# A mixture-of-experts kernel: the gate and up product waits for its own low part alone, and the down low part gets a semaphore of its own

## The chip, the cores and the metric
The kernel runs on 1 core of one Trainium2 chip. The time is the device time of one execution in microseconds (us); lower is better. TensorE is called PE here, VectorE DVE, ScalarE ACT, GpSimd POOL and SyncE SP, as in the profile.

## The reference, cut to what matters
Two layers run one after the other on 1,024 tokens of width 512 (two sequences of 512). Each is a cross attention and a mixture of experts, both behind a layer norm and added to x. The change touches the two mixtures of experts alone:

```
# first layer: 8 experts, 2 a token, inner width 256
h0 = ragged_dot(sorted_x, wi_0, group_sizes)
h1 = ragged_dot(sorted_x, wi_1, group_sizes)
out = ragged_dot(silu(h0) * h1, wo, group_sizes)      # then weighted and summed for each token
...
# second layer: 32 experts, 8 a token, inner width 192
g = silu(einsum('th,ehi->eti', xt, w_gate))
u = einsum('th,ehi->eti', xt, w_up)
y = einsum('eti,eih->eth', g * u, w_down)
out = einsum('eth,te->th', y, full_w)                 # full_w is 0 but for a token's 8 experts
```

## The kernel before, in words
The program is written engine by engine: each engine has its own function, its instructions run in the order in which they are written, and semaphores join the engines. Each value of 32 bits that goes into a matmul is split into a high and a low half of 16 bits, and a product is three passes (high by high, high by low, low by high; `three`, L191).

A mixture of experts is an object of the class `Experts`, made twice: `exp0` for the first layer (the first expert stage, about 275 to 408 us of the span) and `exp1` for the second (the second expert stage, about 588 to 942 us). The tokens are listed by expert, each expert's list is cut into tiles of 128 tokens, and a loop runs over these tiles, four in one turn: 20 tiles for 8 experts in the first stage and 80 for 32 in the second. How many tiles an expert has is known only at run time, from a table in SBUF. So each engine asks at each tile whether the expert changes, and splits new weights if it does.

What the engines do for tile t, in the order of the code:

- POOL (`pool_quad`): gathers the rows of tile t+5 (L1464) and adds the result of tile t-2 to x in DRAM (L1474, a scatter-add). There are two accumulators in DRAM, `acc_d[0]` and `acc_d[1]`, used in turn; a scatter-add waits for the one before it on its accumulator to have landed (the semaphore `scat`). Rows gathered have 4 buffers, results 4 too, two of each in `mid` and two in the arena of `xT`.
- PE (`pe_quad`): transposes the rows of tile t+1 (`turn_rows`, L1258), makes the gate and up product of tile t (`gate_up`, 12 matmuls at L191), transposes h of tile t-1 (`turn_h`, L1273) and makes the down product of tile t-2 (`down`, L1285).
- ACT (`act_quad`): moves the transposed rows of tile t+1 (L1321), silu of tile t (L1327), moves the transposed h of tile t-1 (L1332), moves the result of tile t-2 (L1341), and where tile t+3 begins an expert, copies the high halves of its weights, gate and up (L1161) and then down (L1165).
- DVE (`dve_quad`): prepares the row numbers, makes h of tile t (L1399), splits it into halves (the last of these is L1417 in the second stage), and where tile t+2 begins an expert, takes the low halves of its weights (`split_lo`): gate and up at L1170, then down at L1172. Only after that comes h of tile t+1.
- SP (`sp`): loads the weights of the experts into a ring of raw buffers, 2 in the first stage and 4 in the second. It reloads a buffer when its expert has been split (L1140), in the first stage also only when the load before has landed (L1143).

One semaphore, `w_lo`, counts the experts whose low halves are ready. It is raised by the second of the two instructions of `split_lo`, L1172. Two engines wait for it: PE in `gate_up` (L1262) before the gate and up product of the expert's tiles, and SP before the reload. `down` has no wait for weights of its own: it needs h of its tile, which DVE makes after `split_lo` in its own order.

Of the kernel before, what the change touches and what calls it, by code (L numbers as in the profile page):

```python
# [6 lines left out]
ALU = mybir.AluOpType  # L7
# [14 lines left out]
def program(nc, x_in, ctx_in, ctx_turned, mask_in, wq, wk, wv, wo, g0_in, wi0, wi1, wo0, g1_in, wg1, wu1, wd1, out):  # L22
# [15 lines left out]
    with ctx:  # L38
        def sem(name):
            return ctx.enter_context(nc.semaphore(name))  # L40
# [71 lines left out]
        def bank(b, n=1):  # L112
            return pst[:, 512 * b:512 * (b + n)]
# [72 lines left out]
        def three(pe, dst, parts, stationary, moving):  # L186

            k, last = 0, None
            for c in parts:
                for a, b in PASSES:  # L190
                    last = nc.tensor.matmul(dst, stationary(a, c), moving(b, c), start=(k == 0),  # L191
                                            stop=(k == 3 * len(parts) - 1))
                    k += 1
            return last
# [146 lines left out]
        def pool_prep(pool):  # L341
# [27 lines left out]
            for k in range(NCT):  # L369
# [5 lines left out]
                nc.gpsimd.tensor_tensor(ctxN[:, 1, k, :], craw[k % 4], ctxN[:, 0, k, :], ALU.subtract).then_inc(ctx_lo, 1)  # L375

        def sp_prep(sp):
            xt = x_in.rearrange("b (t p) d -> p (b t) d", p=P)
            ct = ctx_in.rearrange("b (t p) d -> p (b t) d", p=P)
# [3 lines left out]
            for i in range(NT):  # L383
                sp.dma_start(x_sb[:, i, :], xt[:, i, :]).then_inc(x_in_s[i], 16)
            exp0.blank_sp(sp)
            sp.dma_start(g0r, g0_in.rearrange("(c p) e -> p c e", p=P)).then_inc(g_in_s, 16)
            sp.dma_start(g1r[:], g1_in).then_inc(g_in_s, 16)
# [15 lines left out]
            for k in range(NCT - 4):  # L403
                sp.wait_ge(ctx_lo, k + 1)
                cload(k + 4)
                if k < NCT - NTS:
                    sp.wait_ge(t_lo_s, k + 1)
                    tload(k + NTS)
                if k == 8:
                    sp.wait_ge(zero_s, 1)  # L410
                    exp0.zero_sp(sp, acc_d)
# [394 lines left out]
        class Experts:  # L806
# [20 lines left out]
            def __init__(self, name, wg, wu, wd, router, K, before, group, before_tiles):  # L827
# [80 lines left out]
                self.w_in = [sem(f"{name}_weights_loaded_{i}") for i in range(R // 2)]  # L908
                self.w_there = sem(f"{name}_weights_there") if R == 4 else self.w_in[0]
                self.w_hi = sem(f"{name}_weight_high_parts")  # L910
                self.w_lo = sem(f"{name}_weight_low_parts")
                self.blank_s = sem(f"{name}_blank_table_ready")
                self.wrow_in = sem(f"{name}_router_weights_stored")
                self.listed = [sem(f"{name}_tokens_listed_{i}") for i in range(2)]
# [217 lines left out]
            def sp(self, sp):  # L1132

                R = self.R
                if R == 4:
                    self.landed(sp, R - 2, R // 2)
                with sp.Fori(1, self.E // R) as it:
                    for s in range(R):
                        e = R * it + s
                        sp.wait_ge(self.w_lo, e - R + 1)  # L1140
                        sp.sem_inc(go_sp, 1)
                        if R == 2:
                            sp.wait_ge(self.w_in[0], 16 * self.NLD * e)  # L1143
                            sp.sem_inc(go_sp, 1)
                        self.load(sp, e, s)
                        if R == 4:
                            self.landed(sp, s + 1, 2 * it + (s + 1) // 2)
                if R == 4:
                    self.landed(sp, 1, self.E // 2)
# [17 lines left out]
            def split_lo(self, dve, e):  # L1167
                r, s = e % self.R, e % 4
                dve.wait_ge(self.w_hi, 2 * e + 1)
                nc.vector.tensor_tensor(self.gu[:, s, 1, :, :], self.gur[:, r, :, :], self.gu[:, s, 0, :, :], ALU.subtract)  # L1170
                dve.wait_ge(self.w_hi, 2 * e + 2)
                nc.vector.tensor_tensor(self.d[:, s, 1, :, :], self.dr[:, r, :, :], self.d[:, s, 0, :, :], ALU.subtract).then_inc(self.w_lo, 1)  # L1172

            def experts(self, eng, it, first, n):

# [83 lines left out]
                last.then_inc(self.x_full, 1)  # L1259

            def gate_up(self, pe, t, p, e):
                pe.wait_ge(self.w_lo, e + 1)  # L1262
                pe.wait_ge(self.xgt_s, t + 1 + self.CR)
                pe.wait_ge(self.h_s, t - 1 + self.CR)
                s = e % 4
                three(pe, bank(p)[:, 0:2 * self.I], range(ND), lambda h, d: self.xgT[p][:, h, d, :],
                      lambda h, d: self.gu[:, s, h, d, :]).then_inc(self.gu_full, 1)
# [392 lines left out]
```

## Time and profile before
| | before |
|---|---|
| time, median of 3 runs | 956.7 us (955.2 to 958.67) |
| the profiled execution's own time | 963.59 us |
| its span, first to last instruction | 961.8 us |
| mean granted TensorE clock | 0.927 |
| PE busy | 776.8 us (81%) |
| PE weight loads busy | 433.3 us (45%) |
| DVE busy | 535.9 us (56%) |
| ACT busy | 517.3 us (54%) |
| POOL busy | 455.7 us (47%) |
| HBM | 157 GB/s over the span |

The time is that of a run without the profiler; everything else is from one execution taken by the hardware profiler. Busy shares are averages over stages with different limits. "Idle before" is the time that an engine stood still just before an instruction, and the arrow names what ended it.

### The profile page before, as it was taken

What the parts mean: (1) busy time and instruction counts of PE and PEld (TensorE: products, weight loads), DVE (VectorE), ACT (ScalarE), POOL (GpSimd) and SP (SyncE); (2) the same over time, 40 slices, a digit from 0 to 9 for tenths busy, and PEclk for the clock granted to TensorE, in tenths of its full rate; (3) what the DMA queues carried; (4) which work ended last, traced back from release to release, by engine and by line L of the source; (5) the groups of instructions that cost most, each with busy time, mean ns of one, the idle gap of its engine ahead of it and who ended that gap; (6) DMA issues with size and microseconds to landing.
All of it is one profiled execution on the core that took longest, in us unless ns stands there. A gap on an engine that the chain in (4) does not pass through costs nothing.

```text
span 961.8 us, 19102 instructions
## 1 busy us (share of the span) xinstructions
PE 776.8 (81%) x5216; PEld 433.3 (45%) x5217; DVE 535.9 (56%) x1504; ACT 517.3 (54%) x782; POOL 455.7 (47%) x373
## 2 busy tenths in 40 slices
PE   3999999999838989367699715989889889898880
PEld 2444455554424545134355303555555555555540
DVE  5553445565453555165688541674675764566642
ACT  6533244544445765223555423777687777677650
POOL 3882000000142667420067774566776766667760
PEclk9999999999958999779799856999999999999995
DMA  8562200100045797791111105799899999999778
GB/s 281 179 217 94 66 33 23 35 23 34 29 132 152 191 250 140 175 324 65 44 46 47 46 15 156 193 280 257 219 257 285 259 258 229 245 240 237 143 135 284
DMA packets 108780, 151.89 MB, mean 158 GB/s; under 512 B 18464, under 2 KB 59680, under 8 KB 108736
## 3 DMA queue, kind: packets, MB, share of 16 engines
q1 hardware_dynamic: 80000, 93.49, 29.9%
q0 software_dynamic: 26144, 57.65, 28.1%
q8 instruction: 24, 0.39, 0.2%
q10 hardware_dynamic: 2592, 0.19, 0.2%
q14 instruction: 20, 0.16, 0.1%
HBM read 108.43 MB, written 42.86 MB: 157 GB/s over the span
## 4 chain that ended last, share of the span: by engine, by line
PE 48%; DMA 12%; issue 12%; DVE 12%; ACT 6%; DVEq 3%; ACTq 3%; POOL 2%; SPq 2%; POOLq 0%
PE pst L191 39%; DMA x_rows<-xT,row_no 4%; PE pst L1285 4%; DVE big L1172 3%; DMA big<-in_L_ffn_wo_dram 2%; PE pst L506 2%; DMA mid<-moe_normalised_rows,row_no 2%; POOL moe_tokens_of_experts L1013 2%; ACT mid L1321 1%; ACTq L1184 1%; DVE mid L1399 1%; DMA big<-x_rows 1%; ACT big L1165 1%; PE pst L1258 1%; DVEq L1177 1%
## 5 line engine op out<-in xcount | busy, mean ns | idle before, releaser
L191 PE MATMUL pst<-big,mid 128*128 (+1 forms) x1392 | 273.0, 347 | 39.7 <-DVE big L1172 24.0
L1013 POOL DMA_INDIRECT moe_tokens_of_experts<-token_no,small x80 | 84.6, 1057 | 274.0 <-DVE small L1066 253.9
L191 PEld LDWEIGHTS pst<-big,mid 128*128 128x128 f16 x1392 | 133.1, 98 | 146.5 <-issue 55.0
L1285 PE MATMUL pst<-big,mid 128*128 x520 | 129.9, 383 | 1.9 <-ACT mid L1332 1.4
L1321 ACT ACTIVATE mid<-pst 128x1024 f16<-128x1024 f16 x102 | 104.4, 1024 | 41.4 <-PE pst L1258 40.0
L1474 POOL DMA_INDIRECT x_rows<-mid,row_no x50 | 93.7, 1874 | 50.7 <-DMA x_rows<-xT,row_no 19.8
L1474 POOL DMA_INDIRECT x_rows<-xT,row_no x50 | 90.6, 1812 | 55.3 <-DMA x_rows<-mid,row_no 17.3
L1399 DVE SCALAR_TENSOR_TENSOR mid<-pst,small,mid 128x192 f32<-128x192 f32 (+1 forms) x100 | 42.7, 427 | 120.3 <-ACT mid L1327 120.2
L191 PE MATMUL pst<-ctxN,mid 128*128 128x512 f16 x384 | 91.8, 399 | 3.2 <-ACT mid L632 3.2
L1464 POOL DMA_INDIRECT xT<-moe_normalised_rows,row_no x54 | 59.6, 1104 | 37.4 <-issue 15.3
L1170 DVE TENSOR_TENSOR big<-big (+2 forms) x40 | 74.6, 1865 | 3.8 <-issue 0.2
L1161 ACT ACTIVATE big<-big (+2 forms) x40 | 62.8, 1570 | 24.9 <-issue 17.6
L1464 POOL DMA_INDIRECT mid<-moe_normalised_rows,row_no x56 | 59.8, 1068 | 34.4 <-issue 24.0
L1327 ACT ACTIVATE mid<-pst 128x192 f32<-128x192 f32 (+1 forms) x100 | 33.9, 339 | 66.0 <-PE pst L191 66.0
L1285 PEld LDWEIGHTS pst<-big,mid 128*128 128x128 f16 x520 | 47.2, 99 | 41.4 <-issue 4.1
L191 PEld LDWEIGHTS pst<-ctxN,mid 128*128 128x128 f16 x384 | 38.9, 102 | 51.5 <-issue 11.6
L1332 ACT ACTIVATE mid<-pst 128x384 f16<-128x384 f16 (+1 forms) x100 | 50.9, 509 | 0.6 <-PE pst L1273 0.6
L1172 DVE TENSOR_TENSOR big<-big (+1 forms) x40 | 48.8, 1220 | 0.0
L191 PE MATMUL pst<-ctxT,xT 128*128 128x512 f16 x192 | 46.6, 397 | 1.4 <-DVE xT L453 1.4
L191 PE MATMUL pst<-ctxT,big 128*128 128x512 f16 x192 | 42.7, 379 | 1.4 <-DVE big L337 1.4
L1165 ACT ACTIVATE big<-big (+1 forms) x40 | 41.7, 1043 | 2.7 <-issue 1.8
L1341 ACT ACTIVATE xT<-pst 128x512 f32<-128x512 f32 x50 | 30.1, 602 | 22.5 <-PE pst L1285 19.1
(212 smaller groups left out, 1214.5 us busy)
## 6 DMA issues: line engine op xcount, KB each, us to landing
big<-in_L_ffn_w_gate_dram SPq DMA_DIRECT2D x32, 384.0 KB
big<-in_L_ffn_w_up_dram SPq DMA_DIRECT2D x32, 384.0 KB
big<-in_L_ffn_wi_dram SPq DMA_DIRECT2D x16, 512.0 KB
big<-in_L_ffn_w_down_dram SPq DMA_DIRECT2D x32, 256.0 KB
big<-in_L_ffn_w_down_dram SPq DMA_DIRECT2D x64, 128.0 KB
moe_normalised_rows<-xn SPq DMA_DIRECT2D x18, 256.0 KB, 2.0
mid<-in_ctx_dram SPq DMA_DIRECT2D x16, 256.0 KB, 3.9
big<-in_ctx_turned_dram SPq DMA_DIRECT2D x16, 256.0 KB, 4.6
```

What stands on the lines that cost most here:

```text
L191: last = nc.tensor.matmul(dst, stationary(a, c), moving(b, c), start=(k == 0), stop=(k == 3 * len(parts) - 1))
L1013: nc.gpsimd.indirect_dma_start(out=self.tab_d[:, :], out_offset=bass.IndirectOffsetOnAxis(ap=self.addr[j % 2][:, k:k + 1], axis=0), in_=to ...
L1161: nc.scalar.activation(self.gu[:, s, 0, :, :], self.gur[:, r, :, :], ACT.Copy).then_inc(self.w_hi, 1)
L1165: nc.scalar.activation(self.d[:, s, 0, :, :], self.dr[:, r, :, :], ACT.Copy).then_inc(self.w_hi, 1)
L1170: nc.vector.tensor_tensor(self.gu[:, s, 1, :, :], self.gur[:, r, :, :], self.gu[:, s, 0, :, :], ALU.subtract)
L1172: nc.vector.tensor_tensor(self.d[:, s, 1, :, :], self.dr[:, r, :, :], self.d[:, s, 0, :, :], ALU.subtract).then_inc(self.w_lo, 1)
L1285: last = nc.tensor.matmul(bank(6 + p), hT[:, k, :], self.d[:, s, h, c, :], start=(q == 0), stop=(q == len(seq) - 1))
L1321: nc.scalar.activation(self.xgT[p], bank16(2 + p).rearrange("p (h d t) -> p h d t", h=2, d=ND), ACT.Copy).then_inc(self.xgt_s, 1)
L1332: nc.scalar.activation(self.hT[p][:, 0:self.NTR, :], bank16(4)[:, 0:self.NTR * P].rearrange("p (c t) -> p c t", t=P), ACT.Copy).then_inc(s ...
L1399: nc.vector.scalar_tensor_tensor(self.h[p], bank(p)[:, self.I:2 * self.I], self.wc[p], self.sil[p], ALU.mult, ALU.mult).then_inc(self.h_s, 1)
L1464: nc.gpsimd.indirect_dma_start(out=self.xg[g].bitcast(U32), out_offset=None, in_=self.rows_d[:, :], in_offset=bass.IndirectOffsetOnAxis(ap ...
L1474: nc.gpsimd.indirect_dma_start(out=acc_d[p][:, :], out_offset=bass.IndirectOffsetOnAxis(ap=self.si[g], axis=0), in_=self.y[g], in_offset=N ...
```

## The change
`w_lo` becomes two semaphores. `wgu_lo` is raised by the gate and up split (L1170) and is what `gate_up` on PE waits for. `wd_lo` is raised by the down split (L1172) and is what SP's reload waits for. The counts are the same, one an expert. No instruction is added or moved on any engine; two semaphores are (one for each stage), and one increment an expert.

```diff
-                self.w_lo = sem(f"{name}_weight_low_parts")
+                self.wgu_lo = sem(f"{name}_gate_up_low_part")
+                self.wd_lo = sem(f"{name}_down_low_part")
...
                         e = R * it + s
-                        sp.wait_ge(self.w_lo, e - R + 1)
+                        sp.wait_ge(self.wd_lo, e - R + 1)
                         sp.sem_inc(go_sp, 1)
...
             def split_lo(self, dve, e):
                 r, s = e % self.R, e % 4
                 dve.wait_ge(self.w_hi, 2 * e + 1)
-                nc.vector.tensor_tensor(self.gu[:, s, 1, :, :], self.gur[:, r, :, :], self.gu[:, s, 0, :, :], ALU.subtract)
+                nc.vector.tensor_tensor(self.gu[:, s, 1, :, :], self.gur[:, r, :, :], self.gu[:, s, 0, :, :], ALU.subtract).then_inc(self.wgu_lo, 1)
                 dve.wait_ge(self.w_hi, 2 * e + 2)
-                nc.vector.tensor_tensor(self.d[:, s, 1, :, :], self.dr[:, r, :, :], self.d[:, s, 0, :, :], ALU.subtract).then_inc(self.w_lo, 1)
+                nc.vector.tensor_tensor(self.d[:, s, 1, :, :], self.dr[:, r, :, :], self.d[:, s, 0, :, :], ALU.subtract).then_inc(self.wd_lo, 1)
...
             def gate_up(self, pe, t, p, e):
-                pe.wait_ge(self.w_lo, e + 1)
+                pe.wait_ge(self.wgu_lo, e + 1)
```

## Rows read from the trace of the kernel before
**Rows 1.** Busy time by stretch: stretch, its length, engines, granted clock, DMA share, GB/s.
```profile
588.00:640.00 52.00, 44.20 (x339) 27.78 (x338) 27.45 (x95) 36.63 (x54) 29.57 (x24) 0.96 0.77 208
640.00:880.00 240.00, 213.84 (x1584) 129.12 (x1583) 154.23 (x498) 177.31 (x274) 163.28 (x112) 1.00 0.95 250
880.00:930.00 50.00, 44.48 (x334) 27.18 (x335) 28.15 (x107) 32.98 (x54) 36.31 (x27) 1.00 0.80 156
```
**Rows 2.** Waits of PE, 275 to 408 us: total us, times, longest us.
```profile
PE pst L191 <- DVE big L1172: 4.9, 6, 1.8
```
**Rows 3.** Waits of PE, 588 to 640 us.
```profile
PE pst L191 <- DVE big L1172: 2.4, 3, 1.0
```
**Rows 4.** Waits of PE, 640 to 880 us.
```profile
PE pst L191 <- DVE big L1172: 13.6, 18, 1.0
...
PE pst L1258 <- DMA xT<-moe_normalised_rows,row_no: 2.4, 3, 1.1
PE pst L1258 <- DMA mid<-moe_normalised_rows,row_no: 1.8, 1, 1.8
```
**Rows 5.** Waits of PE, 880 to 930 us: all that there are.
```profile
PE pst L191 <- DVE big L1172: 3.2, 4, 1.0
PE pst L191 <- ACT mid L1321: 2.0, 3, 1.0
PE pst L1258 <- issue: 0.6, 2, 0.3
```
**Rows 6.** Timeline, 785 to 795 us: start, length, engine, line, [idle before <-releaser].
```profile
788.30 1.76 DVE L1170 TENSOR_TENSOR big<-big  x1
...
789.98 1.22 DVE L1172 TENSOR_TENSOR big<-big  x1
...
791.30 0.41 DVE L1399 SCALAR_TENSOR_TENSOR mid<-pst,small,mid 128x192 f32<-128x192 f32 x1
...
791.59 2.12 PE L191 MATMUL pst<-big,mid 128*128 x12 [0.87 <-DVE big L1172]
...
792.31 0.22 DVE L1417 TENSOR_TENSOR mid<-mid 128x64 f16<-128x64 f32 x1
...
793.55 0.33 PE L1273 MATMUL pst<-id,mid 128*128 128x128 f16 x3
```
**Rows 7.** Waits of SP's queue, 640 to 880 us.
```profile
SPq L1141 <- DVE big L1172: 157.7, 23, 14.0
```
**Rows 8.** The chain that ended last, 328 to 356 us: start, length, what.
```profile
332.05 8.86 DMA big<-in_L_ffn_wo_dram
...
342.34 10.89 DMA big<-in_L_ffn_wo_dram
```
**Rows 9.** Timeline of the first expert stage, at three changes of expert.
```profile
297.65 2.29 DVE L1170 TENSOR_TENSOR big<-big  x1 [0.18 <-issue]
...
301.27 2.76 PE L191 MATMUL pst<-big,mid 128*128 x12 [1.83 <-DVE big L1172]
...
316.28 2.76 PE L191 MATMUL pst<-big,mid 128*128 x12 [0.53 <-DVE big L1172]
...
363.54 1.91 ACT L1161 ACTIVATE big<-big  x1 [1.13 <-DMA big<-in_L_ffn_wo_dram]
...
372.82 2.76 PE L191 MATMUL pst<-big,mid 128*128 x12 [0.59 <-DVE big L1172]
```
**Rows 10.** The chain that ended last, 808 to 822 us.
```profile
810.10 8.79 DMA x_rows<-xT,row_no
```
**Rows 11.** Timeline of POOL, 819 to 822 us.
```profile
819.78 2.61 POOL L1474 DMA_INDIRECT x_rows<-mid,row_no  x1 [3.55 <-DMA x_rows<-xT,row_no]
```
**Rows 12.** POOL's scatter-adds, 640 to 880 us: count, busy us, mean ns, idle before us.
```profile
L1474 POOL DMA_INDIRECT x_rows<-mid,row_no x28 | 51.1, 1826 | 28.7 <-DMA x_rows<-xT,row_no 15.0 <-DVE row_no L1394 5.8 <-issue 4.2
L1474 POOL DMA_INDIRECT x_rows<-xT,row_no x28 | 49.4, 1763 | 30.3 <-DMA x_rows<-mid,row_no 11.6 <-PE pst L1258 4.9 <-DVE row_no L1382 4.3
```
**Rows 13.** The chain that ended last, 930 to 945 us.
```profile
936.74 4.73 DMA x_rows<-xT,row_no
```

## The prediction
> **What bounds the kernel now.** I read the page first, then the time by stretch, then who waits for whom on PE, then a timeline of one change of expert, and last the chain that ended last together with GpSimd's queue. The page says that PE is the busiest engine; the stretches [rows 1] say why that is not enough. From 640 to 880 us, 240 us of the second expert stage, PE is busy 213.8 us, and the 16 DMA engines are busy 0.95 of the time at 250 GB/s. Before and after it (588 to 640, 880 to 930) the DMA share is 0.77 and 0.80. So there are two candidates for the bound in the long middle, and PE alone at both ends. The change acts on one wait of PE: the first matmul of the gate and up product (L191) held by DVE's L1172. It costs 4.9 us in 6 waits in the first expert stage [rows 2], and in the second 2.4 us in 3 waits up to 640, 13.6 us in 18 from 640 to 880, 3.2 us in 4 after that [rows 3 to 5]: 24.1 us in 31 waits. This is all that the change can touch directly.
>
> **One change of expert** [rows 6]. The order of the code is: DVE finishes h of a tile, then splits the weights of the expert two tiles ahead (L1170 gate and up, L1172 down), then makes h of the next tile. In the rows, L1170 ends at 788.30 + 1.76 = 790.06, L1172 at 789.98 + 1.22 = 791.20, and PE starts the product at 791.59, 0.39 us after that, having been idle for 0.87 us. It was therefore free at 790.72.
>
> *What is removed.* With the new wait the earliest start is 790.06 + 0.39 = 790.45. That is before PE is free, so the whole 0.87 us goes. In general a wait shrinks by up to 791.20 - 790.06 = 1.14 us; only the longest of the 31, 1.83 us [rows 2], is longer than that, and 0.7 us of it stays.
>
> *What is late next.* After the product PE transposes h of the tile before (L1273), and that h is made behind L1172, which does not move: L1399 starts at 791.30 and the last part of h (L1417) ends at 792.31 + 0.22 = 792.53. PE's transpose stood at 793.55. Moved forward by 0.87 it would stand at 792.68, behind 792.53. So this next wait is just covered; with a lag of some tenths it takes back at most 0.2 us from the longest waits (1.0 us [rows 4]). I cost it at nothing; if the cover is gone, 31 times 0.2 is 6 us.
>
> *What is added.* L1170 now raises a semaphore, as L1172 does already. L1172 starts 0.08 us before L1170 ends, without a semaphore between them; bounds from the same rows are 0 and that overlap, 0.08 x 40 = 3 us over all 40 experts if it were lost. I take 0, because DVE's next instruction has nothing to wait for. The reload on SP waits for the same instruction as before under another name; SP waits for it in all 23 loads of the middle [rows 7], so a load starts earlier exactly when L1172 runs earlier. No instruction changes place on any engine, and none is added.
>
> **First expert stage.** Two weight buffers there, so a load waits for the split two experts back and for the load before it. The chain shows two such loads end to end, 332.05 + 8.86 and 342.34 + 10.89 us [rows 8]: what PE gains between them is lost waiting for weights, what it gains before them starts them earlier. Before them stand the wait of 1.83 us, of which 1.14 goes (L1170 ends at 297.65 + 2.29 = 299.94; PE started at 301.27), and one of 0.53 us [rows 9]. Then ACT waits 1.13 us for the last expert's weights at 363.54, which swallows the wait just before it; the last expert's own, 0.59 us at 372.82, comes after all loads. Kept: 1.14 + 0.53 + 0.59 = **2.3 us** of 4.9.
>
> **Second stage, 588 to 640.** DMA share 0.77, nothing else full: I keep the 2.4 us [rows 3], **2.4 us**.
>
> **Second stage, 640 to 880.** Here GpSimd issues a gather and a scatter-add for each tile, in one queue. A scatter-add waits for the one before it on the same accumulator to land. In the chain one is issued at 810.10 and lands 8.79 us later, at 818.89; the next one of that accumulator starts at 819.78 after an idle 3.55 us [rows 10, 11]. Over the stretch GpSimd is busy 163.3 us of 240, and its 56 scatter-adds stand behind 28.7 + 30.3 = 59.0 us of idle time [rows 12]: 222 of 240 us are its own work or those waits. 56 tiles in 240 us is 4.29 us a tile; the pair of scatter-adds above, 9.68 us for two tiles, is 4.84. PE is already waiting for gathers, 2.4 + 1.8 us in 4 waits [rows 4], which says that it has caught up with GpSimd in places. A PE that is faster by 13.6 us meets these waits more often. Bounds: 0, if GpSimd's queue sets the pace throughout; and 240 x (1 - 0.95) = 12 us, if the DMA engines fill up entirely. I take **0**, because the rows next to the question are those 222 us, with only 18 us of play, and nothing in the change shortens a landing. The stretch keeps its length and starts 2.4 us earlier.
>
> **Second stage, after 880.** The weights are all in, DMA share 0.80, PE waits for no gather any more [rows 5], and the last scatter-add of the chain takes 4.73 us, not 8.79 [rows 13]. PE leads again, so its 4 waits go: **3.2 us**.
>
> Sum: 2.3 + 2.4 + 0 + 3.2 = 7.9 us. The profiled execution took 963.59 us with a span of 961.8; it would take 955.7. The three timed runs have their median at 956.7, 0.7% below the profiled one; 956.7 - 7.9 gives **948.8 us**, 0.8% less.
>
> The Trainium skill has a rule that would count differently: its page Perfetto Trace Analysis, section Identifying the Most-Contended Engine, wants DMA judged by HBM utilization and not by occupancy, which it calls misleading with 16 engines, and it puts 100% at 358 GB/s. By that 250 GB/s is 70%, the DMA engines would have room, and the middle's 13.6 us would be kept too; by the row's 0.95 [rows 1] they have none.
>
> **Rivals.**
> 1. *PE leads all the way.* The landings are slow only because GpSimd can take its time, and it speeds up when PE does. For it: PE's waits for gathers are only 4.2 us in 240, and weights never hold ACT there. Against it: the 59.0 us. Then all is kept but the 0.7 us of the longest wait and the 1.9 us that the loads of the first stage swallow: 24.1 - 2.6 = 21.5 us, 935.2 us. Anything over 12 us of gain counts here. Chance 0.14.
> 2. *Nothing that can be measured.* Either the wait for h (L1273) takes the place of the one removed, or GpSimd still trails PE after 880 and the 3.2 + 2.4 us are lost too. Then the first stage alone gains, 2.3 us, 954.4 us. For it: the queue is GpSimd's own at 880 as well. Against: h is ready 0.15 us before it is wanted, and landings get short at the end. Chance 0.17.
> 3. *Slower.* PE and with it L1172 run earlier at first, SP's loads start earlier, and more scatter-adds meet a load. One that does takes 8.79 us instead of 4.73; two accumulators share the delay, so each costs about 2.0 us of GpSimd's queue. From 4 more of them the 7.9 us are gone, with 8 more the time is 956.7 - 7.9 + 16 = 965 us. Against: at 0.95 hardly any scatter-add in the middle goes without a load beside it now. Chance 0.05.
>
> **How the numbers follow.** My forecast, a gain of 3 to 12 us, has 0.64. A measurement of this kernel can tell about 0.3%, 2.9 us, from no change. Faster: 0.64 + 0.14 = 0.78; same: 0.17; slower: 0.05. The range goes from nearly the whole of rival 1 (938, a gain of 18.7) to 956 (0.7 left), which leaves out some 0.05 below and 0.13 above. The likeliest case's own range is 944.7 to 953.7.
>
> **What would show it.** PE's waits on the down split are gone and at most about 2 us remain on L1170. The end of the first expert stage comes 2.3 us earlier against the span's start. From 640 to 880 as many tiles pass as before, while PE's waits for gathers grow from 4.2 us to about 15. After 880 the four waits are gone and the last product ends about 8 us earlier. I am wrong if GpSimd's idle time before scatter-adds falls well below 59 us in the middle (rival 1), if PE's waits on the last part of h reach several us (rival 2), or if the landings grow (rival 3).

## The result, and the profile after

| | before | changed |
|---|---|---|
| time, median of 12 runs | 959.35 us (955.2 to 964.09) | 955.78 us (951.64 to 958.48) |
| ratio | | 0.9957, 95% interval 0.9937 to 0.9977 |
| profiled execution, its span | 963.59, 961.8 us | 952.63, 950.8 us |

The change makes the kernel 0.43% faster, 4.1 us (2.2 to 6.0 by the interval). Forecast were 7.9 us and a time of 948.8 us. Of the 7.0 us between 948.8 and 955.78, 2.65 are the base (its median is 959.35 over 12 runs, where the three runs shown gave 956.7), and the rest is a gain about half as large as the sum. The two profiled executions differ by 11.0 us, much more than the medians: the one of before lies at the slow end of its runs and the one of the changed kernel at the quick end. So single profiles are read below for who waits for whom, and lengths are compared over several of them.

Lines after the first edited one have moved by one (L1172 is now L1173, L1474 is L1475). Time by stretch of the changed kernel, cut at the same places of the program as [rows 1] to within a tile:

```profile
586.00:635.00 49.00, 44.65 (x328) 27.21 (x329) 28.64 (x97) 38.10 (x55) 26.78 (x22) 0.97 0.79 216
635.00:875.00 240.00, 215.90 (x1592) 128.59 (x1591) 155.60 (x505) 178.66 (x274) 166.13 (x113) 1.00 0.97 253
875.00:920.00 45.00, 41.85 (x315) 25.42 (x314) 26.34 (x97) 31.64 (x52) 33.49 (x26) 1.00 0.83 148
```

In the long middle PE passes 1592 matmuls in 240 us, where it passed 1584. What it waits for there (us in total, times, longest):

```profile
PE pst L1259 <- DMA mid<-moe_normalised_rows,row_no: 10.7, 9, 1.9
PE pst L1259 <- DMA xT<-moe_normalised_rows,row_no: 6.0, 8, 1.4
PE pst L191 <- ACT mid L1322: 3.2, 7, 0.7
PE pst L1259 <- issue: 3.0, 6, 1.0
PE pst L1274 <- DVE mid L1418: 0.6, 2, 0.3
```

The 13.6 us of [rows 4] are gone, and the waits for gathers have grown from 4.2 to 16.7 us. GpSimd's scatter-adds in the same stretch stand behind 33.4 + 23.4 = 56.8 us of idle time, against 59.0 [rows 12]:

```profile
L1475 POOL DMA_INDIRECT x_rows<-xT,row_no x28 | 51.6, 1843 | 33.4 <-DMA x_rows<-mid,row_no 19.6 <-DVE row_no L1395 7.0 <-issue 4.0
L1475 POOL DMA_INDIRECT x_rows<-mid,row_no x28 | 47.6, 1701 | 23.4 <-DMA x_rows<-xT,row_no 12.1 <-issue 5.6 <-ACT xT L1342 3.0
```

After 875 us the four waits of [rows 5] are gone too, and waits on "issue" have come instead, 1.8 us where there were 0.6:

```profile
PE pst L1259 <- issue: 1.8, 2, 1.0
PE pst L191 <- ACT mid L1322: 1.2, 2, 0.6
PE pst L1274 <- DVE mid L1418: 0.2, 1, 0.2
```

In the first stage one wait for the split is left, the longest, and it has the predicted length; the wait for ACT's move of the rows has grown from 2.7 to 4.7 us:

```profile
PE pst L191 <- ACT mid L1322: 4.7, 4, 1.7
...
PE pst L191 <- DVE big L1171: 0.7, 1, 0.7
```

### The profile page after: what moved, and what is told of

Its sections match the earlier page's. It is cut to its first block, busy times and chain, and to the rows that moved or that the text cites. A ratio compares the mean times of both kernels' runs of the same rounds, so it can differ in the third digit from the quotient of the medians.

```text
span 950.8 us, 19102 instructions
## 1 busy us (share of the span) xinstructions
PE 774.2 (81%) x5216; PEld 432.0 (45%) x5217; DVE 537.1 (56%) x1504; ACT 518.8 (55%) x782; POOL 454.9 (48%) x373
## 4 chain that ended last, share of the span: by engine, by line
PE 47%; DMA 23%; issue 9%; DVE 8%; ACT 5%; POOL 3%; SPq 2%; DVEq 1%; ACTq 1%; POOLq 0%
PE pst L191 38%; DMA x_rows<-mid,row_no 8%; DMA x_rows<-xT,row_no 6%; PE pst L1286 3%; DMA big<-in_L_ffn_wo_dram 3%; DMA mid<-moe_normalised_rows,row_no 3%; PE pst L506 2%; POOL moe_tokens_of_experts L1014 2%; PE pst L1259 1%; DMA big<-x_rows 1%; DVE big L1173 1%; PE pst L973 1%; POOL x_rows L1475 1%; SPq L1529 1%; DMA xT<-moe_normalised_rows,row_no 1%
## 5 line engine op out<-in xcount | busy, mean ns | idle before, releaser
L1475 POOL DMA_INDIRECT x_rows<-xT,row_no x50 | 91.8, 1837 | 54.9 <-DMA x_rows<-mid,row_no 24.3
L1475 POOL DMA_INDIRECT x_rows<-mid,row_no x50 | 89.4, 1788 | 44.2 <-DMA x_rows<-xT,row_no 17.0
L191 PE MATMUL pst<-ctxN,mid 128*128 128x512 f16 x384 | 89.5, 392 | 3.2 <-ACT mid L632 3.2
L1465 POOL DMA_INDIRECT xT<-moe_normalised_rows,row_no x54 | 60.8, 1126 | 35.5 <-issue 14.4
L1465 POOL DMA_INDIRECT mid<-moe_normalised_rows,row_no x56 | 61.1, 1091 | 32.5 <-issue 21.1
L1328 ACT ACTIVATE mid<-pst 128x192 f32<-128x192 f32 (+1 forms) x100 | 33.8, 338 | 50.7 <-PE pst L191 50.7
L1173 DVE TENSOR_TENSOR big<-big (+1 forms) x40 | 48.7, 1218 | 0.0
L1259 PE MATMUL pst<-id,mid 128*128 128x128 f16 x416 | 32.4, 221 | 20.0 <-DMA mid<-moe_normalised_rows,row_no 14.4
```

The lines of the kernel that those rows point to most:

```text
L1259: last = nc.tensor.transpose(bank16(2 + g % 2)[:, c * P:(c + 1) * P], self.xg[g][:, c * P:(c + 1) * P], id16[:])
L1465: nc.gpsimd.indirect_dma_start(out=self.xg[g].bitcast(U32), out_offset=None, in_=self.rows_d[:, :], in_offset=bass.IndirectOffsetOnAxis(ap ...
L1475: nc.gpsimd.indirect_dma_start(out=acc_d[p][:, :], out_offset=bass.IndirectOffsetOnAxis(ap=self.si[g], axis=0), in_=self.y[g], in_offset=N ...
```

## The experiments

Theories at the start: the recorded sum; *Q*, GpSimd's queue, held by scatter-adds that land one after the other on two accumulators, swallows the gain; *D*, the DMA engines are full; *P*, PE's own next wait swallows it. *T* was formed after the second series. "Base" below is b16.

All lengths in this table run between the starts of the first matmuls of gate and up products, each from one trace: the first stage from tile 1 to tile 19, the second from tile 0 to 12, 12 to 69 and 69 to 79. "Turn" is PE's idle time ahead of the transposes that open a round of four tiles (ahead of the product for ll), summed over 19 rounds of the second stage. A gather that comes late at that place is counted with it: 6.4 of the 12.0 us of the changed kernel, 1.8 of the 3.5 of before, 5.1 of the 20.3 of a16, 6.6 of the 18.3 of dl_a.

| kernel | ratio to before (interval) | first | 0-12 | 12-69 | 69-79 | turn |
|---|---|---|---|---|---|---|
| before | 1 | 90.5 | 50.6 | 241.1 | 42.8 | 3.5 |
| changed | 0.9957 (0.9937-0.9977) | 87.5 | 48.5 | 239.9 | 40.8 | 12.0 |
| b16 | 1.0031 (1.0007-1.0056) | 91.4 | 50.6 | 241.0 | 42.8 | 11.8 |
| a16 | 0.9962 (0.9945-0.9979) | 88.1 | 49.8 | 241.2 | 42.4 | 20.3 |
| s1only | 1.0020 (0.9999-1.0042) | 90.8 | 50.7 | 243.2 | 43.8 | |
| s2only | 1.0008 (0.9987-1.0029) | 90.6 | 49.3 | 238.6 | 41.3 | |
| nr_b | 1.0016 (0.9996-1.0036) | 91.2 | 50.5 | 238.7 | 42.8 | 8.8 |
| nr_a | 0.9902 (0.9873-0.9930) | 87.6 | 49.6 | 233.8 | 41.5 | 18.6 |
| acc4_b | 1.0056 (1.0034-1.0079) | 88.9 | 50.5 | 239.5 | 43.1 | 9.8 |
| acc4_a | 1.0005 (0.9982-1.0028) | 91.0 | 48.1 | 234.4 | 41.4 | 17.7 |
| ll_b | 1.0033 (1.0012-1.0054) | 91.4 | 51.5 | 240.4 | 42.8 | 12.9 |
| ll_a | 1.0032 (1.0010-1.0055) | 88.9 | 50.0 | 240.8 | 41.6 | 21.4 |
| dl_a | 0.9991 (0.9963-1.0019) | 89.1 | 49.2 | 243.7 | 40.3 | 18.3 |
| lldl_a | 1.0013 (0.9986-1.0040) | 90.4 | 49.8 | 244.6 | 40.2 | 21.1 |
| nr_un_b | 1.0101 (1.0072-1.0130) | 91.2 | 55.5 | 246.0 | 42.5 | 16.8 |
| nr_un_a | 1.0001 (0.9983-1.0020) | 87.7 | 54.6 | 240.7 | 40.2 | 20.9 |
| nr_dl_a | 0.9868 (0.9838-0.9898) | 88.6 | 49.0 | 231.7 | 40.7 | 13.4 |
| un_a | 1.0039 (1.0018-1.0060) | 90.3 | 55.5 | 245.3 | 40.0 | 22.5 |
| nr_sl_a | 0.9846 (0.9801-0.9892) | 88.6 | 49.0 | 231.2 | 40.9 | 2.9 |
| sl_a | 0.9940 (0.9916-0.9964) | 87.8 | 49.4 | 237.8 | 40.7 | 3.8 |

### The change by stage

All experiments hold the row of expert numbers in 16-bit integers:

```diff
-                self.etab = carve(mid, 10368, NE, I32)[0:1, :]
+                self.etab = carve(mid, 10368, NE, U16)[0:1, :]
```

b16 is before and a16 the changed kernel with that line. s1only has the change in the first stage alone (s2only, with the condition the other way round, in the second); `low` is the gate and up split, and `self.paired` is true for the second stage:

```diff
...
+                if not self.paired:
+                    low.then_inc(self.wgu_lo, 1)
...
-                pe.wait_ge(self.wgu_lo, e + 1)
+                pe.wait_ge(self.wgu_lo if not self.paired else self.wd_lo, e + 1)
```

> The kernel before, with one line altered in all four kernels of this series: the row of expert numbers is held in 16-bit integers instead of 32-bit ones; no instruction is added and none changes place. Every theory: the same time as the kernel before (ratio 0.998 to 1.002). It is the base for the next three, and gives a second profile of the kernel before.

> The changed kernel on the 16-bit row of expert numbers. The whole change: 0.43% less than the kernel before (0.9957, interval 0.9937 to 0.9977) was measured for it once. If the recorded sum is right except for scatter in that measurement, 7.9 us, 0.9918; if the sum of what the two stages keep is smaller, 0.9957 again. Waits of PE for DVE's low parts: about 25 us in the base, at most 2 us here.

> The change in the first expert stage alone (two buffers of weights); in the second stage PE waits for the down low part as before. Theory A, the recorded sum: 2.3 us, ratio 0.9976. Theory B, the loads of the first stage swallow nothing and all 4.9 - 0.7 us are kept: 4.2 us, 0.9956, and then the second stage gives nothing at all. Theory C, the weight loads swallow all: 1.000.

> The change in the second expert stage alone. Theory A, the recorded sum: 2.4 us before 640 us and 3.2 us after 880 us are kept, 5.6 us, ratio 0.9942. Theory B, GpSimd's queue sets the pace of the whole second stage, ends included: 0, ratio 1.000, and the whole gain is the first stage's. Theory C, between: what is measured of the whole change, 4.1 us, less 2.3 us of the first stage, 1.8 us, 0.998: one end is kept, the other is not.

The base was not neutral: 1.0031. A likely reason stands in the rows of the line that loads expert numbers into registers (duration min/median/max in ns; PEldq is PE's sequencer), of before and then of b16, from 640 to 880 us:

```profile
L1177 PEldq TENSOR_LOAD <-mid x15: 814/824/1069, 641.4 to 878.9; - x15
```
```profile
L1178 PEldq TENSOR_LOAD <-mid x15: 1458/1502/2110, 640.2 to 877.5; - x15
```

The load of six numbers takes 1.50 us from the 16-bit row and 0.82 from the 32-bit row. That this costs the 3 us is argued: in the traces the second stage of b16 is no longer than that of before (334.3 and 334.5 us). ACT's load of the same row grows too, from 0.55 to 1.12 us. So the 16-bit series makes the turns of PE's and ACT's loops longer than they are in the pair under study, and its sizes are not carried over without saying so.

Against b16 the whole change gives 0.9962/1.0031, 6.6 us less; the second stage alone 0.9977, 2.2 us; the first alone 0.9989, 1.1 us. The half-widths of two intervals taken together make each of these uncertain by some 3 us, so all three theories on the split stay possible by time; theory B of s1only (the first stage gives everything) has least for it. By the traces both stages give: about 3 us in the first (90.8 to 87.8 over b16, before, s2only against a16 and changed; s1only's trace, 90.8, shows no gain), and in the second 50.6 to 49.2, 241.8 to 239.9 and 43.1 to 41.5 (three traces on each side).

### Without the reloads of weights

In the second stage the loop over experts loads nothing any more:

```diff
...
-                        self.load(sp, e, s)
+                        if R == 2:
+                            self.load(sp, e, s)
+                        else:
+                            sp.sem_inc(self.w_there, 1)
```

> The kernel before without the 28 reloads of weights in the second stage (experts 4 to 31 are computed with the weights of the first four; every split, product, gather and scatter-add stays). From the first to the last gate and up product the second stage takes 334.4 us in the base. If DMA traffic or the slow landings beside it set its pace, it gets shorter here, to PE's own pace: 334.4 us less the 9 us or so of waits for gathers and rows and a part of the issue waits, about 320 us, with all of PE's waits for the down split (17.6 to 19.2 us in the base) still there or more. If PE's own chain sets the pace, it stays within 3 us of 334.

> The changed kernel without the reloads of the second stage, to be held against its pair without the change. Theory Q or D (scatter-adds land slowly beside weight loads, or the DMA engines are full): with the loads gone, the change brings nearly the whole of what PE waited for, the second stage is 14 to 19 us shorter than that of its pair (in the kernels with loads 1 to 5 us). Theory P (PE's next wait, for h or for ACT's rows, takes the place of the one removed): still 1 to 5 us, and PE's waits on the last part of h or on ACT's move of the rows grow by 10 us or more against the pair.

The second stage of nr_b takes 332.0 us, within 3 us of the 334.3 of its base: without the change PE's own chain sets the pace there, not the loads. The second stage of nr_a is 7.1 us shorter than that of nr_b (332.0 to 324.9), and the timed difference for both stages is 0.9902/1.0016, 11 us. That is between the theories: more than with the loads, and not half of what PE waited for. Waits of PE in the second stage, 590 to 935 us, of nr_b:

```profile
PE pst L192 <- DVE big L1173: 16.6, 20, 1.2
PE pst L192 <- ACT mid L1322: 8.1, 12, 1.1
PE pst L1259 <- issue: 7.4, 14, 0.8
```

and of nr_a:

```profile
PE pst L1260 <- issue: 15.3, 15, 1.4
PE pst L192 <- ACT mid L1323: 8.3, 16, 0.8
PE pst L1260 <- ACT mid L1323: 3.3, 3, 1.4
```

16.6 us are removed, and 7.9 us of "issue" ahead of the transposes come in their place. All of it stands at one place of the program, the first transposes of a round of four tiles ("turn" in the table, 8.8 to 18.6). One such turn in nr_b, the last part of h and what PE does after it:

```profile
689.72 0.22 DVE L1418 TENSOR_TENSOR mid<-mid 128x64 f16<-128x64 f32 x1
...
691.13 1.24 PE L1286 MATMUL pst<-big,mid 128*128 x5
...
692.89 0.62 PE L1259 MATMUL pst<-id,mid 128*128 128x128 f16 x8 [0.52 <-issue]
```

and in nr_a:

```profile
682.13 0.22 DVE L1419 TENSOR_TENSOR mid<-mid 128x64 f16<-128x64 f32 x1
...
682.63 1.25 PE L1287 MATMUL pst<-big,mid 128*128 x5
...
685.26 0.62 PE L1260 MATMUL pst<-id,mid 128*128 128x128 f16 x8 [1.38 <-issue]
```

In nr_b the next round starts 692.89 - 689.94 = 2.95 us after the last part of h, in nr_a 685.26 - 682.35 = 2.91 us. Over 16 rounds from tile 16 on the median is 2.95 and 2.92 us. In the pair under study it is never under 2.27 us in these rounds, 0.6 less, as its load is 0.6 to 0.7 shorter. PE's sequencer stands in `turn_h` until h is there, then issues the rest of the tile, branches back and loads the expert numbers (at 683.5 us in nr_a, 1.46 us), and only then comes to the next transposes. In nr_b, PE had lost time at the split, h was ahead of it, and most of the load lay beside the down product. In nr_a, PE is earlier and h is not, and the same load lies bare. This is theory T: what PE gains ahead of h it gives back at the turn. The Trainium skill describes the sequencer so (Perfetto Trace Analysis, section Sequencer Loop): it pushes engine instructions into a queue and executes control instructions itself. The rows agree, as the profile puts the load on PE's sequencer and nothing on PE.

### Four accumulators

`self.NA` is 4 in the second stage and 2 in the first, and j now counts from the first landing of accumulator p:

```diff
...
-                p = g % 2
+                p = g % self.NA
...
-                pool.wait_ge(self.scat[p], 16 * (j + 2))
+                pool.wait_ge(self.scat[p], 16 * j)
```

> The kernel before with four accumulators for the scatter-adds of the second stage in place of two, so that a scatter-add waits for the one four tiles back (accumulators 2 and 3 are set to zero early and left out of the final sum, whose loads are those of before). Weight loads and bytes stay. Theory Q (the chain of landings holds GpSimd): its idle time before scatter-adds, 59 us from 640 to 880 us, falls below 15, and PE's waits for gathers go to 0; PE's waits for the down split stay. Theory D (DMA engines full): the idle time moves elsewhere and the second stage keeps its 334 us within 3.

> Four accumulators with the change in the second stage alone, against the pair without the change. Theory Q: with the chain of landings out of the way, the second stage is 14 to 19 us shorter than the pair's. Theory D: the DMA engines, busy 0.95 of the time, are the limit, and it is only 1 to 7 us shorter, with PE waiting for gathers or ACT for weights. Theory P: 1 to 5 us, with the waits on h or on the moved rows grown.

The waits speak for Q and against D. In the middle of acc4_a the DMA engines are busier than in any stretch above, and they move more:

```profile
650.00:885.00 235.00, 215.57 (x1604) 130.29 (x1601) 149.07 (x504) 178.33 (x272) 173.72 (x116) 1.00 1.00 260
```

yet PE waits for no gather; all its waits from 650 to 885 us are

```profile
PE pst L1269 <- issue: 10.6, 11, 1.4
PE pst L192 <- ACT mid L1332: 6.6, 13, 0.9
PE pst L1269 <- ACT mid L1332: 1.4, 1, 1.4
PE pst L192 <- issue: 0.2, 1, 0.2
```

and GpSimd's idle time ahead of scatter-adds falls to 31.2 us, none of it put down to a landing:

```profile
L1488 POOL DMA_INDIRECT x_rows<-mid,row_no x29 | 59.7, 2059 | 14.1 <-issue 10.4 <-ACT mid L1355 2.8 <-DVE row_no L1396 0.9
L1488 POOL DMA_INDIRECT x_rows<-xT,row_no x29 | 57.9, 1997 | 17.1 <-issue 11.8 <-ACT xT L1355 2.7 <-DVE row_no L1408 1.6
```

The second stage gains 9.2 us from the change here (333.1 to 324.0), against 4.9 with two accumulators (means of three traces on each side); the timed difference, 1.0005/1.0056, is 4.9 us, with some 3 either way. By time alone D's 1 to 7 us is not excluded, and acc4_b's unchanged second stage is what D forecast; D fails on the waits that it forecast: in acc4_a's middle PE waits for no gather, and ACT 0.4 us for weights. Q's 14 to 19 us and its idle time below 15 were missed: the turn takes the rest (9.8 to 17.7), as without reloads. Without the change the four accumulators bring little (333.1 us; before and base 334.5 and 334.3): the chain of landings binds only once PE is quicker. As a kernel it does not pay: acc4_b is 0.56% slower than before. Both also set two more accumulators to zero, and outside the lengths of the table they take 545 and 542 us, the other kernels 532 to 539.

### The turn of PE's loop

ll moves PE's load behind the first transposes of a round, dl_a takes h out from behind the down split (the cut shows its second stage, where DVE's list e starts one tile earlier; the first stage keeps both splits together), lldl_a does both:

```diff
...
-                e = self.experts(pe, it, -2, 6)
                 for q in range(4):
...
+                    if q == 0:
+                        e = self.experts(pe, it, -2, 6)
```
```diff
...
-                    with dve.If(e[q + 1] > e[q]):
-                        self.split_lo(dve, e[q + 1])
+                    with dve.If(e[q + 2] > e[q + 1]):
+                        self.split_gu_lo(dve, e[q + 2])
...
+                        with dve.If(e[q + 1] > e[q]):
+                            self.split_d_lo(dve, e[q + 1])
```

> The kernel before with one line moved: PE loads the expert numbers of four tiles behind the first turn of rows of each round of its loop, not ahead of it. The load takes 1.46 us and stands ahead of the first transpose; with it behind, the 8 transposes run beside it. Theory T (the turn of PE's loop, held by this load, is a bound of its own): PE's idle time before the first turn of rows of a round, 0.46 to 0.62 us in the bases, goes, and 0.1 to 0.5 us a round, 2 to 9 us of the second stage, are gained unless the wait for the down split takes them: ratio 0.991 to 1.001 to the base without it. Other theories: no difference.

> The changed kernel with that line moved. Theory T: the change only moved half a microsecond a round from the wait for the down split to the turn of the loop (idle before the first turn of rows 0.98 to 1.07 us, before the change 0.46 to 0.62), so here more of the change is kept: 2 to 9 us less than the changed kernel (0.9962 to the kernel before becomes 0.987 to 0.994), if gathers do not take it back; waits for gathers, 9.5 to 16.8 us in the changed kernel, grow if they do. Theory Q or D alone: no difference to the changed kernel, with gathers waited for in the same way.

> The changed kernel, but in the second stage DVE splits the down weights of an expert one tile later, behind the last part of h of the next tile instead of ahead of it; so h, too, stops waiting for the down split. Theory T: the last part of h, from which PE's next round starts 2.92 us later, comes up to 1.2 us earlier at a change of expert; idle time before a round's first turn of rows falls from 1.0 to about 0.5 us, 9 us in all, of which the gathers leave 2 to 9 us: 0.987 to 0.994 to the kernel before. Against it: the reload of weights waits for the down split and starts a tile, 4 us, later; if weights have no such slack, ACT waits for them and the stage gets longer, by up to 1 us for each of 28 experts.

> Both together: the load of expert numbers behind the first turn of rows, and the down split behind the next h. Theory T: no less than the better of the two alone, 0.985 to 0.993 to the kernel before; what is left are waits for gathers. Theory Q or D alone: like the changed kernel, 0.996.

T's forecasts of time missed in ll_a, dl_a and lldl_a. That of ll_b (0.991 to 1.001 to its base) holds the measured 1.0002, but it holds no change as well and so tells nothing. In ll the idle time moved whole, from the transposes to the product behind them (12.9 and 21.4 us): the load still stands ahead of the product, and 0.6 us of transposes beside it were not the part that counted. ll_a is even 0.7% slower than a16 with about the same second stage in its trace; this is not explained. In dl_a the second stage stays at 333.2 us (a16: 333.5), and the likely reason is that gathers take what h gives: they cost PE 13.1 us in the trace, 9.2 in that of a16. By time dl_a is no gain either, 0.9991 against 0.9962, and neither is lldl_a.

Taken to the kernels without reloads, and with half as many turns, eight tiles a round with ten numbers a load:

```diff
...
-                with pe.Fori(1, nq) as it:
-                    self.pe_quad(pe, it, False)
+                    with pe.Fori(0, pairs) as k:
+                        self.pe_quad(pe, 2 * k + 1, False, 2)
+                    self.pe_quad(pe, 2 * pairs + 1, False)
```

> The kernel before without the reloads of the second stage (experts 4 to 31 use the weights of the first four), and PE's loop of that stage goes over eight tiles a round instead of four, so that PE branches and loads expert numbers half as often; the other engines' loops stay. Theory T (turn of PE's loop): idle time ahead of the first turn of rows of every fourth tile falls from 8.8 us to about 4.5; a part of the gain is taken by the wait for the down split, 16.6 us in the pair, which stays or grows: second stage 328 to 332 us, against 332.0. Other theories: 332.0 and 8.8 as before.

> The same with the change. Theory T: idle time ahead of the first turn of rows of every fourth tile falls from 18.6 us to about 9.5, and the second stage from 324.9 us to 315 to 319; the change is then worth 10 to 14 us there, not 7.1. If something else paces PE (ACT's move of the rows, h as such), the idle time turns up at the next product or at the turn of h instead, and the second stage stays at 323 to 326 us.

> The changed kernel without the reloads, and DVE splits the down weights of an expert one tile later, behind the last part of the next h. Theory T: PE's round starts 2.92 us after the last part of h also here; of 16 turns read in the pair, six stand at a change of expert and wait 1.38 us instead of 0.85, so 6 x 0.5 = 3 us are gained there and up to 0.35 us at each of the others where h comes earlier: second stage 318 to 322 us against 324.9. If h isn't held by the down split: 324 to 326.

> The changed kernel, all weights loaded, with eight tiles a round of PE's loop in the second stage. Theory T with the limit of GpSimd and DMA behind it: idle time at the turn of the loop halves, and waits for gathers take back more than half of the 9 us: 1 to 4 us less than the changed kernel, ratio 0.992 to 0.996 to the kernel before. If the turn of the loop were the only limit: 0.987.

nr_dl_a came as T has it: 321.5 us against 324.9, with 13.4 us of turn against 18.6. So part of the turn's growth, some 5 us here and about half of it, is h standing behind the down split, which the change did not move. The eight-tile rounds missed again, in all three kernels, and for the turn itself there is a reason that helps T: a load of ten numbers takes longer than one of six, in nr_un_a

```profile
L1179 PEldq TENSOR_LOAD <-mid x8: 2392/2395/2951, 638.0 to 875.0; - x8
```

and in nr_a

```profile
L1179 PEldq TENSOR_LOAD <-mid x16: 1459/1464/1977, 649.1 to 898.9; - x16
```

The idle time follows it: 10 turns of mostly 1.9 us or more in nr_un_a, instead of 19 of about 1.0. The eight-tile kernels take 7 to 12 us longer for the second stage all the same, partly in its first twelve tiles (55 us instead of 50), which the load doesn't account for; this is not explained.

The last two kernels therefore shorten the load and keep the rounds:

```diff
-                e = self.experts(pe, it, -2, 6)
+                e = [None, None] + list(self.experts(pe, it, 0, 2))
...
+                    if q == 0:
+                        e[0:2] = self.experts(pe, it, -2, 2)
+                    if q == 1:
+                        e += self.experts(pe, it, 2, 2)
```

> The changed kernel without the reloads of the second stage; PE loads the expert numbers of a round in three parts: two ahead of the first turn of rows, two behind the first product, two behind the second, instead of six ahead. By the two lengths measured, 1.46 us for six and 2.40 us for ten, two take 0.53 us (0.23 each and 0.06). Theory T: the turn is 0.93 us shorter, idle time ahead of the first turn of rows falls from 18.6 us to below 5, and the second stage from 324.9 us to 308 to 315. If not the load but something behind h paces PE: the idle time reappears at the next wait, second stage 322 to 326 us.

> The same with all weights loaded: the changed kernel with the load of expert numbers in three parts in both stages. Theory T with the limit of GpSimd and DMA behind it: the turn's idle time goes in both stages, PE's waits for gathers in the second grow from 9.5 to 16.8 us to 20 to 25, and 2 to 8 us are gained over the changed kernel: ratio 0.988 to 0.994 to the kernel before. If T alone: 0.980 to 0.985. If GpSimd and DMA take all of it: 0.996.

The load of two takes 0.53 us, as reckoned from the other two lengths (sl_a, 640 to 700 us):

```profile
L1179 PEldq TENSOR_LOAD <-mid x10: 518/526/663, 642.9 to 692.2; - x10
```

The turn goes as T says, from 18.6 to 2.9 us without reloads and from 20.3 to 3.8 with them. But of the 15.7 us only 3.8 are kept without reloads (324.9 to 321.1), well short of the forecast 308 to 315. In nr_sl_a PE's waits from 590 to 935 us are now

```profile
PE pst L192 <- ACT mid L1327: 14.3, 26, 1.1
PE pst L1260 <- issue: 2.9, 7, 0.5
```

The other 11.9 us come back further on: 5.9 ahead of the product, as waits for ACT's move of the rows (8.3 to 14.3), 1.7 ahead of the transposes of h, and 4.4 in PE's own busy time (296.0 to 300.4 us between the first and the last product), most of it in the transposes of h and the down product, which stand behind the two later loads. So the turn is one limit of PE's loop and not the only one. With all weights loaded, sl_a waits for gathers as the changed kernel does, 14.4 us and not the 20 to 25 that were forecast:

```profile
PE pst L1260 <- DMA mid<-moe_normalised_rows,row_no: 8.0, 8, 1.8
PE pst L192 <- ACT mid L1327: 7.8, 15, 0.9
PE pst L1260 <- DMA xT<-moe_normalised_rows,row_no: 6.4, 6, 1.9
```

Its ratio to before is 0.9940 (0.9916 to 0.9964): the quickest of the kernels that load all weights, but its interval holds the changed kernel's 0.9957 too, so it isn't shown to beat it.

## Why the prediction was right or wrong, step by step

**What the change can touch.** Right. The waits on the down split are gone, and of the 31 waits the one that was to keep 0.7 us kept 0.7.

**The middle, 640 to 880, costed at 0.** Right in size to about 2 us: tiles 12 to 69 take 239.9 us instead of 241.1 (241.8 and 239.9 as means of three traces). The replacement came as written, gather waits of 16.7 us for a forecast of "about 15", and GpSimd's idle time hardly fell. Of the two reasons given for it one held. It is the chain of landings on two accumulators: with four, the gather waits are gone while the DMA engines are at 1.00. The other, that at 0.95 the DMA engines have no room, is refuted by the same row. There the Trainium skill's rule (Perfetto Trace Analysis, section Identifying the Most-Contended Engine), to judge DMA by HBM utilization and not by occupancy, was the better reading. But what it was taken to imply, that the middle's 13.6 us would then be kept, did not follow: without the queue 5 us of the middle are kept (239.5 to 234.4), as PE has a limit of its own. The prediction also counted the chain of landings too large: of the 59.0 us of idle time [rows 12] put only 15.0 + 11.6 = 26.6 down to landings (31.7 of 56.8 in the changed kernel), so that the queue had more play than the 18 us it was given.

**The ends of the second stage, 2.4 and 3.2 us.** These terms failed. Tiles 0 to 12 gained 1.4 us and tiles 69 to 79 1.6 us (means of three traces, two of each three with the 16-bit row), 3.0 instead of 5.6; in the 32-bit pair alone they gained 2.1 and 2.0, 4.1. The timed value for the whole second stage is 2.2 us, with some 3 either way. The step behind it is "What is late next", which costed the wait for h at nothing. It looked at PE's transpose of h, where little was lost indeed (1.5 us in the whole stage where there were 0.5). It overlooked that PE's next round starts a fixed time after that same h, because the load of expert numbers stands between: no matmul and no semaphore, and in the waits only "issue". In the pair under study the turns at the ends (ahead of the products of tiles 4, 8, 12, 72 and 76) cost 0.5 us before and 2.9 after, all of it "issue". Those ahead of tiles 72 and 76, of before and then of the changed kernel:

```profile
897.84 0.62 PE L1258 MATMUL pst<-id,mid 128*128 128x128 f16 x8 [0.34 <-issue]
...
914.28 0.62 PE L1258 MATMUL pst<-id,mid 128*128 128x128 f16 x8
```
```profile
889.61 0.62 PE L1259 MATMUL pst<-id,mid 128*128 128x128 f16 x8 [1.04 <-issue]
...
906.03 0.62 PE L1259 MATMUL pst<-id,mid 128*128 128x128 f16 x8 [0.74 <-issue]
```

So 2.3 us of the 5.6 that were removed came back there, while waits for ACT's move of the rows fell by 1.7 us. In the whole stage "issue" ahead of the transposes goes from 1.5 to 5.5 us, less than in the 16-bit series.

**The first stage, 2.3 us.** The lengths give 3.0 us (90.8 to 87.8). Over all traces whose first stage has the same program but for the row's type they are 91.0 without the change (before, b16, s2only, nr_b, nr_un_b) and 88.7 with it (changed, a16, s1only, nr_a, nr_un_a, un_a), 2.3 us as forecast. The time of s1only, 1.1 us with some 3 either way, can't tell.

**Rivals.** Rival 2 was half the truth: h does take the place of the wait removed, though at the loop's turn and not at L1273. It did not take everything, as the gain can be measured. Rival 1 needed only the landings out of the way; acc4_a shows that this isn't enough. Rival 3 did not happen: in the middle a scatter-add lands 7.0 us after its issue on the mean (4.7 to 9.0), 7.1 before (4.7 to 8.8).

**What stays open.** By lengths in the traces the parts add up to 3.0 + 1.4 + 1.9 + 1.6 = 7.9 us, by the timed runs the change gives 4.1 us (2.2 to 6.0), and in the 16-bit pair 6.6 with some 3 either way. That the lengths add up to the forecast is luck. The three profiled executions without the change in the second stage took on the mean 3.4 us more than the medians of their kernels, the three with it 0.7 us less, so the lengths can overstate the gain by as much as 4 us. In which part is not known, and so the shortfall is traced only for the ends. Traces with the same second stage differ by 3 to 4 us there (a16 333.5, s2only 329.2), and one-line edits moved medians by up to 0.7%, so the split of the 4.1 us is known in its order and not to the microsecond. The chain PE, h, loop turn is shown by nr_dl_a and by the load's length, both with the 16-bit row and without reloads. That it held back the ends in the 32-bit pair is read from that pair's rows; no kernel with a shorter turn was run there.

## What to carry to other kernels

When a wait is taken from an engine, look for what that engine does without a semaphore: in these traces a loop's branch and register loads appeared as "issue" or not at all, lay hidden while the engine was late, and started from whatever its sequencer had waited for last. Before a gain is booked, follow the next thing that stays where it was (here h) to the first place where the sequencer, not the engine, needs it. And a busy share of the DMA engines near 1 did not show that they were the limit here (1.00 in acc4_a, with no wait of PE for a transfer); the waits tell.

## What the runs showed of the hardware

A load of expert numbers into PE's registers took 0.82 us for six 32-bit numbers and 1.46 for six 16-bit ones; of 16-bit numbers, two took 0.53 us and ten 2.39, about 0.23 us each.

A scatter-add of 128 rows into DRAM in the middle of the second stage landed 7.1 us after its issue on the mean in the kernel before, and 5.4 us where no weights were loaded beside it (nr_a, 4.7 to 6.4).

The granted clock of PE during the first product of the first stage was the lower level (0.50, 1.2 GHz) in the profile of before, and the upper (1.00, 2.4 GHz) in that of the changed kernel:

```profile
291.00:293.00 2.00, 2.00 (x5) 0.80 (x6) 0.00 (x0) 1.99 (x2) 1.33 (x2) 0.50 0.41 108
```
```profile
293.30:295.30 2.00, 1.97 (x10) 0.99 (x11) 0.00 (x0) 1.99 (x2) 1.36 (x2) 1.00 0.42 110
```

From the start of its first matmul to that of its last the product took 4.36 and 2.38 us. It took 4.06 us or more in all eight traces without the change in the first stage. With the change it took 2.37 or 2.38 us in six, 2.89 in one, and 4.07 or more in five. Of the change, only the split of the first expert comes ahead of this product, and it was over some 10 us earlier (at 280.8 and 283.5 us). In both profiles PE had run 40 matmuls at L198 and then stood idle for 1.2 us until the first gather; by its end the clock had risen in the changed kernel and not in the one before. The rows do not say what decides it. These 2 us are a part of the 11.0 by which the two profiled executions differ.
